# A feed-forward in a layered kernel: float32 products replaced by three products of operands split into two float32r parts

**Trace summary.** One profiled execution on the slowest core, in us unless ns is written; L12 is line 12 of the kernel. 1 busy time (PEld: TensorE's weight loads), 2 busy tenths in 40 slices (PEclk: granted clock), 3 DMA queues, 4 the chain that ended last, 5 costly groups with the idle time before them and its releaser, 6 DMA issues. The chain is left out here.

```text
span 3903.5 us, 161387 instructions
## 1 busy us (share of the span) xinstructions
PE 3703.2 (95%) x70608; PEld 2688.4 (69%) x70608; DVE 3274.0 (84%) x4767; ACT 2854.2 (73%) x5060; POOL 2384.1 (61%) x1968
## 2 busy tenths in 40 slices
PE   5899999976999999999999999999999999999997
PEld 3222222235888888888888888888888888888885
DVE  7899899956888888888888888888888888888884
ACT  2488888865777777777777777777777777777774
POOL 2000000017777777877778777777777777777784
PEclk7799999998999999999999999999999999999999
DMA  2110000003444344344443344443443443443442
GB/s 89 34 50 26 18 21 18 14 17 107 113 106 116 103 118 119 103 111 111 111 120 108 104 118 111 113 115 104 110 119 108 116 109 103 130 113 103 115 109 56
DMA packets 202559, 360.11 MB, mean 92 GB/s; under 512 B 35518, under 2 KB 74050, under 8 KB 201538
## 3 DMA queue, kind: packets, MB, share of 16 engines
q1 hardware_dynamic: 201794, 348.71, 33.1%
HBM read 236.68 MB, written 111.67 MB: 89 GB/s over the span
## 5 line engine op out<-in xcount | busy, mean ns | idle before, releaser
L1121 POOL TENSOR_TENSOR T<-T 128x1024 f32<-128x1024 f32 x384 | 908.1, 2377 | 27.0 <-DVE T L1600 26.1
L1139 POOL TENSOR_TENSOR T<-T,rn 128x1024 f32<-128x1024 f32 x384 | 731.4, 1905 | 27.1 <-POOL rn L1132 0.4
L706 ACT ACTIVATE E<-p_s 128x512 f32<-128x512 f32 x1024 | 555.8, 596 | 169.4 <-PE p_s L566 164.2
L640 DVE TENSOR_REDUCE negmax<-p_max 128x1 f32<-128x1024 f32 x512 | 605.7, 1221 | 52.1 <-PE p_max L546 38.6
L1211 PE MATMUL PA<-Wqkv,XS 128*128 128x512 f32 x2304 | 633.3, 410 | 10.0 <-DVE XS L1561 8.1
L1211 PEld LDWEIGHTS PA<-Wqkv,XS 128*128 128x128 f32 x2304 | 415.4, 194 | 80.3 <-DVE XS L1561 10.1
L1608 DVE TENSOR_REDUCE ss<-SQ 128x32 f32<-128x2048 f32 x192 | 436.8, 2275 | 0.0
L1239 PE MATMUL PD<-ident,T 128*128 128x128 f32 x3072 | 409.3, 276 | 6.6 <-POOL T L1139 6.4
L1287 PEld LDWEIGHTS PB<-ET,VW 64*64 64x64 f32 x24576 | 377.1, 135 | 53.9 <-DVE T L1600 29.6
L1287 PE MATMUL PB<-ET,VW 64*64 64x32 f32 x24576 | 399.0, 220 | 15.9 <-DVE T L1600 9.6
L1300 PEld LDWEIGHTS PD<-Wo,OT 128*128 128x128 f32 x3072 | 366.2, 192 | 62.1 <-issue 62.1
(11 more groups left out here) (168 smaller groups left out, 6809.6 us busy)
## 6 DMA issues: line engine op xcount, KB each, us to landing
VW<-v_rows SPq DMA_DIRECT2D x768, 256.0 KB, 4.4
v_rows<-Vs SPq DMA_DIRECT2D x192, 512.0 KB, 6.0
Wraw<-in_Wqkv SPq DMA_DIRECT2D x40, 192.0 KB, 5.1
QA<-parts_q SPq DMA_DIRECT2D x384, 16.0 KB
KA<-parts_k SPq DMA_DIRECT2D x192, 32.0 KB
parts_q<-parts SPq DMA_DIRECT2D x8, 384.0 KB, 2.6
parts_k<-parts SPq DMA_DIRECT2D x8, 384.0 KB, 2.6
Wo<-in_Wo SPq DMA_DIRECT2D x12, 256.0 KB, 4.8
```

The costliest lines, as they stand in the source:

```text
L640: dve.tensor_reduce(negmax[:, qh, c, qt:qt + 1], p_max[:, k % 2, :], axis=AX.X, op=ALU.max, negate=True).then_inc(s_mr.sem, 1)
L706: act.activation(E[:, s % 4, c, :], p_s[:, i % 2, :], ACT.Exp, scale=DH ** -0.5)\
L1121: pool.tensor_tensor(out=t_, in0=t_, in1=T2[:, i * HALF:(i + 1) * HALF], op=ALU.add).then_inc(ad.sem, 1)
L1139: pool.tensor_tensor(out=t_, in0=t_, in1=rn[:, p, i * LH:(i + 1) * LH].unsqueeze(2).broadcast_to([P, LH, LD]), op=ALU.mult).then_inc(no.se ...
```

**Timings so far.**

| | before |
|---|---|
| median of 3 runs (lowest to highest) | 3910.28 us (3904.84 to 3911.35) |
| span of the profiled execution | 3903.5 us |
| TensorE matmul busy | 3703.2 us (95%) |
| VectorE busy | 3274.0 us (84%) |
| ScalarE busy | 2854.2 us (73%) |
| GpSimd busy | 2384.1 us (61%) |
| between 2000 and 3800 us of the span: TensorE, VectorE, ScalarE, GpSimd busy | 1775.43, 1537.78, 1364.58, 1403.58 of 1800 us |
| granted clock of TensorE between 2000 and 3800 us | 1.00 |

**Task.**

```python
def ffn_layer(x, g, bln, W1, b1, W2, b2):
    mu = x.mean(-1, keepdims=True)
    var = ((x - mu) ** 2).mean(-1, keepdims=True)
    xn = (x - mu) / jnp.sqrt(var + 1e-05) * g + bln
    hg = xn @ W1 + b1                       # W1: 128 x 682
    a, gate = jnp.split(hg, 2, -1)          # 341 columns each
    return a * jax.nn.gelu(gate, approximate=False) @ W2 + b2

for i in range(DEPTH):                      # DEPTH = 6
    x = attn_layer(shift_tokens(x), Wqkv[i], q_scale[i], k_scale[i], Wo[i]) + x
    x = ffn_layer(shift_tokens(x), ln_g[i], ln_b[i], W1[i], b1[i], W2[i], b2[i]) + x
```

**Patch.** Each gate and value product `W1[:, chunk]` times `fnT` (float32) becomes three products that add up in the same bank: high times high, low times high and high times low. The high parts are copies rounded to float32r by ScalarE, the low parts are differences taken by GpSimd. `fnT` is split once in a step, right behind the normalisation; `W1` is split once in a layer. The float32 `W1` no longer has its own tile: it is loaded into the space of `G` (the Gelu results), from which it is split before the layer's first Gelu. `FIRST_Q`, which places the first projection of slots `d == 2` and `d == 3` within a block of 256 instructions, goes from 100 to 98.

```diff
-    W1 = m.sb("W1", [P, 2 * FF])
+    W1s = m.sb("W1s", [P, 2, 2 * FF], F32R)
...
+    fnS = m.sb("fnS", [P, 2, B * P], F32R)
     G = m.sb("G", [P, NCH, B * P])
     HH = m.sb("HH", [P, NCH, B * P])
+    W1 = G[:, :, :].rearrange("p a n -> p (a n)")[:, 0:2 * FF]
...
+        def split_w1(l):
+            pool.wait_ge(w1s.sem, w1s.at(l, 1))
+            pool.tensor_tensor(out=W1s[:, 1, :], in0=W1, in1=W1s[:, 0, :].bitcast(F32), op=ALU.subtract)\
+                .then_inc(w1s.sem, 1)
+
+        def split_fn(u):
+            pool.wait_ge(fns.sem, fns.at(u, 1))
+            pool.tensor_tensor(out=fnS[:, 1, :], in0=fnT[:, :], in1=fnS[:, 0, :].bitcast(F32), op=ALU.subtract)\
+                .then_inc(fns.sem, 1)
...
             if is_tile(s - 1):
                 rotate(s - 1, 0)
+            if d == 2 and is_step(u - 2) and u % NT == 2:
+                split_w1((u - 2) // NT)
+            if d == 2 and is_step(u - 2):
+                split_fn(u - 2)
             if d == 2 and is_step(u + 1):
                 rotary_table(u + 1)
...
-    BLOCK, FIRST_Q = 256, (105, 105, 100, 100)
+    BLOCK, FIRST_Q = 256, (105, 105, 98, 98)
...
+        def ff_up(u, i, cols):
+            c = CH[i][1]
+            for k, (j, n) in enumerate(((0, 0), (1, 0), (0, 1))):
+                mm = pe.matmul(PC[0:c, i % 2, :], W1s[:, j, cols:cols + c], fnS[:, n, :], start=(k == 0), stop=(k == 2))
+            return mm
+
         def ff_gate(u, i):
-            lo, c = CH[i]
             if i == 0:
-                pe.wait_ge(f3e.sem, f3e.at(u))
+                pe.wait_ge(w1s.sem, w1s.at(u // NT))
+                pe.wait_ge(fns.sem, fns.at(u))
             free(fc_[i % 2])
-            pe.matmul(PC[0:c, i % 2, :], W1[:, FF + lo:FF + lo + c], fnT[:, :], start=True, stop=True)\
-                .then_inc(fg.sem, 1)
+            ff_up(u, i, FF + CH[i][0]).then_inc(fg.sem, 1)
             fc_[i % 2] = (gd.sem, gd.at(u, i + 1))
 
         def ff_value(u, i):
-            lo, c = CH[i]
             free(fc_[i % 2])
-            pe.matmul(PC[0:c, i % 2, :], W1[:, lo:lo + c], fnT[:, :], start=True, stop=True).then_inc(fv.sem, 1)
+            ff_up(u, i, CH[i][0]).then_inc(fv.sem, 1)
             fc_[i % 2] = (hh.sem, hh.at(u, i + 1))
...
             act.activation(fnT[:, :], PC[:, 0, :], ACT.Identity, bias=ln[:, 1:2], scale=ln[:, 0:1])\
                 .then_inc(f3e.sem, 1)
+            act.wait_ge(f3e.sem, f3e.at(u))
+            act.activation(fnS[:, 0, :], fnT[:, :], ACT.Copy).then_inc(fns.sem, 1)
+
+        def split_w1(l):
+            act.activation(W1s[:, 0, :], W1, ACT.Copy).then_inc(w1s.sem, 1)
...
             if is_tile(s):
                 square(s, 1)
+            if d == 1 and is_step(u - 2) and u % NT == 2:
+                split_w1((u - 2) // NT)
```

More of the change, by code:

```diff
@@ L984, in layers @@
     f3e = m.count("l_f3e")
+    fns = m.count("l_fns", 2)
+    w1s = m.count("l_w1s", 2)
     fg = m.count("l_fg", 3)
@@ L1017, in load_ff @@
             for dst, src in (
-                (W1[:, :], ins["W1"][l]),
+                (W1, ins["W1"][l]),
                 (W2[:, 0:2, :], ins["W2"][l, 0:2 * P].rearrange("(a p) n -> p a n", p=P)),
```

**Outcome.** Run time stayed within half a per cent, down by 0.47%.

The changed kernel takes 3894.51 us (median of 4 runs, 3889.7 to 3902.48), the kernel before 3910.82 us (4 runs, 3904.84 to 3917.02). The ratio is 0.9953 with a 95% interval of 0.9933 to 0.9972: about 16 us faster, at least 11 by the interval. The profiled executions are 3891.2 and 3903.5 us long, 12.3 us apart.

The account below looks back on a forecast made before the run. TensorE, nearly always busy in the layers, was taken as the bound. Of 33 us possible, the value chunks' 17 us less 3 us for the splits gave 14 us saved, or 3896 us; predicted 3895 us, range 3870 to 3918.

Parts of the forecast that it names:

- Half of the chunks are off the path: Gate and value chunks on TensorE: the gate's three only lengthen waits for ScalarE and VectorE; the value's three save time.
- The price of a chunk: TensorE's queue: a float32 chunk at 0.855 us becomes three float32r products at 0.74 us, giving back 0.115 us.
- The term for the value chunks: Three value chunks a step, outside the chain of waits: 3 x 0.115 us x 48 = 17 us saved.
- The splits cost little because GpSimd has idle time: GpSimd's 1.3 us subtraction a step fits its 1.80 us idle time; W1's split perhaps 1 us, six times; 3 us charged.
- the way to a loss: Splits push ScalarE and GpSimd past their slack, TensorE's transposes come 0.5 us late: about 3920 us; slower 0.18.

**Why the prediction was right in its total, and where its terms were off.**

The prediction was 3895 us, faster; 3894.5 us was measured. Its main claim was that only half of the saving on TensorE would be seen, because the gate chunks lie beside a chain through other engines. That is what happened, and it is the main cause of the measured outcome: **the three value chunks of a step give back 0.494 us of TensorE's queue, 23.7 us over 48 steps; the gate chunks give back nothing; and the change costs some 12 us elsewhere.** With the value chunks alone put back to one float32 product each the kernel took 3919.2 us, 24.7 us more and above the 3910.8 us of the kernel before. With the gate chunks alone put back it took 3899.7 us, 5 us more in the medians, of which the two traces show 1.3 us in the layers (0.027 us a step).

For what follows: a step has four slots, one for each tile, numbered `d` from 0, and each slot has one attention product on TensorE. A slot's length is the distance from its attention product's start to the next one's, as a mean over 30 steps. The three gate products lie behind the attention product of `d == 1` (the gate slot), the three value products behind that of `d == 2` (the value slot), which went from 15.173 to 14.679 us.

**Half of the chunks are off the path: right.** Gate chunk 2 waits until ScalarE has emptied its bank with the first Gelu, and the attention product of the same slot waits for VectorE's rotation behind ScalarE's squares. Shorter gate chunks made TensorE wait longer: between 1400 and 3800 us of the span the weight loads' wait for the Gelu went from 11.4 us (39 times) to 30.0 us (40 times), and with float32 gate chunks it was 14.3 us (38 times). The gate slot already ended in a wait for another engine, and cheaper products on TensorE did not shorten it.

**The price of a chunk: right sign, too small.** It was worked out as 0.115 us, with the price of six float32r products of the projections (0.247 us each). The rows of the changed kernel show 0.23 us a product, from the starts of two chunks and of what follows them (2438.55 to 2439.93 us for six), so 0.69 us a chunk and 0.165 us saved. The term for the value chunks, set at 17 us, measured 23.7 us. Why the product is 0.017 us cheaper here than in the projections wasn't tried. The Trainium skill ("FP8 and Floating Point Precision", section TensorE Precision Notes) lists true FP32 as four passes through the array. Taken as a bare count, three products for four passes would be an estimated 0.64 us for a float32 chunk of 0.855; the rows show 0.69, so the direction agrees and the size nearly.

**The splits cost little because GpSimd has idle time: wrong in its step, and too small.** The prediction charged 3 us for both splits and put it down to `W1` (it wrote 1 us, six times, and gave no reason for taking 3 us of the 6). That term is not seen: in a step with a `W1` split the first gate chunk starts 0.45 us late, right behind GpSimd's subtraction (which ends at 2499.53 us, the weight load starting at 2499.60), and the gate slot is 15.32 us as before. In the other steps GpSimd's idle time did take up its own 1.27 us: it was idle for 0.71 us before its norms where it had been idle for 1.80. But the later place of its rotation sum (2.40 us) now overlaps an instruction of VectorE that had followed it in all of the 30 steps. VectorE's floor and halving of 128x32 sums, 0.18 us before, takes 1.02 to 1.08 us in 26 of 30 steps (that is where VectorE's extra busy time comes from) and ends 0.04 us after GpSimd's sum each time (at 2439.87 and 2439.83 us in one step). It is the first link of the very chain that sets the gate slot: roots, exponentials, Gelu, squares, rotation. The gate slot is 0.138 us longer for it in the mean, 6.6 us over 48 steps: some 0.2 us or more in 15 of the 30 steps and nothing in the 11 where TensorE's pause, told below, is a longer one. With that one VectorE instruction left out, and everything else of the change kept, the slot was 15.336 us, where the kernel before has 15.322 and the changed one 15.460. With GpSimd's subtraction left out instead, the instruction was back at 0.18 us except in the steps in which GpSimd splits `W1`; there it took 1.39 to 1.41 us. Both runs took 3890 us, 4 us less than the changed kernel, which is less than the runs' own spread; the verdict rests on the slots of the traces and not on those times. In the changed kernel itself the steps with a `W1` split show no longer gate slot (15.32 us at steps 8, 16, 24 and 32), since there the rotation sum comes so late that the halving starts before it: at 2499.97 us in one of them, with the sum at 2500.17. The halving then takes 0.28 to 0.29 us and ends 0.04 us after GpSimd's product for the rotary table.

The prediction had named splits that make the chain late as the way to a loss, at 0.5 us a step. The chain did come late, at about a quarter of that, but by another path: neither GpSimd nor ScalarE ran out of slack, an instruction of VectorE was held up. The Trainium skill states the rule ("SBUF — State Buffer", section Who interferes with whom): VectorE and GpSimd share a pair of ports, `tensor_scalar` is among the VectorE operations that can take both pairs, and then whichever of the two engines issues first keeps the other out for the whole instruction. The traces agree in what they show: the VectorE instruction lasts until GpSimd's has ended, whatever its own 0.18 us, and a memset in its place takes 0.06 us under the same GpSimd instruction.

**A loss that the prediction did not have.** In every step TensorE pauses inside the scores of the slot `d == 1`, behind 54 of their 128 small products, waiting for nothing that the profile shows. Before, the pause is 0.45 to 0.47 us in 28 of 30 steps. In the changed kernel it is 0.44 to 0.46 in 15 of them, 0.71 to 0.77 in nine and between 0 and 1.02 in the other six, 0.553 us in the mean against 0.459, or 4.6 us over 48 steps. The four kernels made from the changed one, with one part put back or left out in each, have it at 0.51 to 0.62 us. What ends it stays open: no run moved only the code. It is no rival for the gain, because it goes the other way, and putting the value chunks back took the whole gain away with the value slot back at 15.182 us, while the pause (0.621 us) made only 0.07 us a step of it. It does share its loss with the halving's: where the pause is 0.71 us or more the gate slot is 15.32 or 15.33 us, and with the usual pause and a held-up halving 15.52 or more. So the 6.6 and 4.6 us add up as measured, but taking away one of them would not give back just that much.

The total came out close by luck, because the errors offset each other: the value chunks gave some 7 us more than their term, the splits and the pause took some 9 us more. The slots add up to 11.6 us saved where 14 were forecast; the medians differ by 16 us, with an interval that holds both.

**What to carry to other kernels.**

Before a cheaper form of a matmul is priced, find for each of its places what ends the slot it stands in: where TensorE already waits for another engine, the saving turns into a longer wait (here all of the gate's, none of the value's). Before work is added to GpSimd in its idle time, look at what moves back behind it, and whether that then runs together with a VectorE instruction on SBUF data that stands at the head of a chain; here a 0.18 us instruction held up for 0.85 us mattered more than the added 1.27 us. When the effect is a few us in 3900, mean distances between like instructions of a regular trace tell apart what the medians of a few runs can't; here the part before the layers, which no edit touched, alone differed by up to 12 us between executions.

**What the runs showed of the hardware that was not expected.**

- A VectorE `tensor_scalar` on 128x32 float32 in SBUF takes 0.18 us alone, 1.02 to 1.08 us in the changed kernel when it meets a running GpSimd `tensor_tensor` of 128x1024, and up to 1.41 us with the low part subtracted once. In all 40 such cases of the changed kernel it ends 0.04 us after GpSimd's instruction. A VectorE memset of one column under the same GpSimd instruction takes 0.06 us.
- Six float32r products of 128x512 hold TensorE's queue for 1.48 us in the projections and for 1.38 us in the feed-forward chunks, at the same number of weight loads.
- TensorE's unexplained pause in the scores comes in sizes about 0.27 us apart (0.18, 0.45, 0.72 and 1.0 us) from step to step of the same program, behind the same 54 of 128 products in all 30 steps of each kernel.
